# Gate and lin products in two pieces of 256 columns

**Trace summary.** How to read it: one execution, slowest core, us unless ns; L and a number is a source line. 1 busy time by engine, 2 the same in 40 slices (tenths; PEclk the granted TensorE clock), 3 DMA queues, 4 the chain that set the end, 5 groups by cost and what they waited for, 6 DMA issues and landing times.

```text
span 2862.3 us, 38058 instructions
## 1 busy us (share of the span) xinstructions
PE 2763.5 (97%) x12664; PEld 1259.9 (44%) x12664; DVE 1717.9 (60%) x4417; ACT 738.8 (26%) x1263; POOL 454.9 (16%) x516
## 2 busy tenths in 40 slices
PE   6758999999999999999999999999999999999999
PEld 2323444444444444444444444444444444444444
DVE  7767576574747557474755747475574747557411
ACT  5243322222222222222222222222222222212211
POOL 0001112121111212111121211112121111212111
PEclk9879999999999999999999999999999999999999
DMA  6424240110303011030302103030210303021110
GB/s 238 140 56 94 45 133 16 56 55 22 88 4 92 15 55 55 22 88 4 92 15 59 52 22 89 7 89 15 63 48 22 88 7 89 14 67 44 24 40 15
DMA packets 224666, 160.22 MB, mean 56 GB/s; under 512 B 175152, under 2 KB 176432, under 8 KB 221984
## 3 DMA queue, kind: packets, MB, share of 16 engines
q1 hardware_dynamic: 224544, 159.00, 19.7%
HBM read 83.27 MB, written 33.75 MB: 41 GB/s over the span
## 4 chain that ended last, share of the span: by engine, by line
PE 91%; DVE 4%; issue 1%; DMA 1%; ACT 1%; SPq 1%; POOL 0%; POOLq 0%; DVEq 0%; ACTq 0%
PE lin_ps L510 8%; PE lin_ps L511 8%; PE lin_ps L512 8%; PE gate_ps L510 7%; PE acc L535 7%; PE gate_ps L511 7%; PE gate_ps L512 7%; PE acc L536 7%; PE acc L537 7%; PE bank L510 7%; PE bank L511 7%; PE bank L512 7%; DMA xa<-in_L_attn_X 0%; PE bank L553 0%; DMA w<-in_L_attn_W_in 0%
## 5 line engine op out<-in xcount | busy, mean ns | idle before, releaser
L1407 POOL TENSOR_TENSOR hl<-hid,hl 128x512 f16<-128x512 f32 x256 | 309.9, 1211 | 1868.8 <-ACT hl L1247 1868.8
L1046 DVE SCALAR_TENSOR_TENSOR hid<-lin_ps,u,hid 128x512 f32<-128x512 f32 x256 | 192.0, 750 | 495.7 <-PE lin_ps L512 453.7
L510 PE MATMUL gate_ps<-h2t,w 128*128 128x512 f16 x1024 | 388.8, 380 | 7.7 <-DMA w<-xb 4.2
L510 PE MATMUL lin_ps<-h2t,w 128*128 128x512 f16 x1024 | 389.1, 380 | 6.8 <-DVE hid L1046 6.8
L511 PE MATMUL lin_ps<-h2t,w 128*128 128x512 f16 x1024 | 389.0, 380 | 0.0
L512 PE MATMUL lin_ps<-h2t,w 128*128 128x512 f16 x1024 | 388.9, 380 | 0.0
L511 PE MATMUL gate_ps<-h2t,w 128*128 128x512 f16 x1024 | 388.8, 380 | 0.0
L512 PE MATMUL gate_ps<-h2t,w 128*128 128x512 f16 x1024 | 388.7, 380 | 0.0
L535 PE MATMUL acc<-w2t,hl 128*128 128x512 f16 x1024 | 388.1, 379 | 0.5 <-DVE xb L1050 0.4
L536 PE MATMUL acc<-w2t,hl 128*128 128x512 f16 x1024 | 388.1, 379 | 0.0
L537 PE MATMUL acc<-w2t,hl 128*128 128x512 f16 x1024 | 388.1, 379 | 0.0
(11 more groups left out here) (244 smaller groups left out, 3530.0 us busy)
## 6 DMA issues: line engine op xcount, KB each, us to landing
xa<-in_L_attn_X SPq DMA_DIRECT2D x16, 1024.0 KB, 5.8
x_rows<-xa SPq DMA_DIRECT2D x64, 256.0 KB, 2.2
xb<-x_rows SPq DMA_DIRECT2D x16, 1024.0 KB, 5.9
block_out<-xb SPq DMA_DIRECT2D x64, 256.0 KB, 2.0
ca<-mod_rows SPq DMA_DIRECT2D x32, 256.0 KB, 4.7
sa<-mod_rows SPq DMA_DIRECT2D x32, 256.0 KB, 5.4
w<-in_L_ffn_W SPq DMA_DIRECT2D x8, 1024.0 KB, 7.6
w<-in_L_wmod SPq DMA_DIRECT2D x6, 1024.0 KB, 7.4
```

The lines of the kernel that those rows point to most:

```text
L510: pe.matmul(ps, lh, rh, start=k == 0, stop=False)
L1046: dve.scalar_tensor_tensor(hid[:], lin_ps[:], u13[:, J + j:J + j + 1], hid[:], ALU.mult, ALU.mult).then_inc(hid_done, 1)
L1407: pool.tensor_tensor(hl[:, j % 2, 1], hid[:], hl[:, j % 2, 0], ALU.subtract).then_inc(lo_done, 1)
```

**Old kernel.**

| what | before |
|---|---|
| time, median of 3 runs | 2865.16 us (2864.37 to 2866.11) |
| time of the profiled execution | 2864.42 us |
| its span | 2862.3 us |
| TensorE busy | 2763.5 us (97%), 12664 matmuls |
| weight loads | 1259.9 us (44%), 12664 loads |
| VectorE busy | 1717.9 us (60%) |
| ScalarE busy | 738.8 us (26%) |
| GpSimd busy | 454.9 us (16%) |

**Reference program.**

```python
h = _layernorm(x, axis=-1) * (1 + cb) + sb
up_gate = jnp.einsum('bsd,hd->bsh', x, W1)      # x is h here
up_lin = jnp.einsum('bsd,hd->bsh', x, W3)
hidden = jax.nn.silu(up_gate) * up_lin
hidden = fwht(hidden)                           # Walsh-Hadamard transform over the 2048
out = jnp.einsum('bsh,dh->bsd', hidden, W2)
x = x + gb * out
```

**Change tried.** Each gate and each lin product of 512 columns is made as two products of 256 columns, one after the other, in the two halves of the same PSUM bank. Each half has its own twelve matmuls, with the same weights, loaded again for the second half. The waits ahead of a product stay, and the signal comes after the last matmul of the second half.

```diff
-                    three(ps[:], [((w13[:, j, w, 0, c], w13[:, j, w, 1, c]), (h2t[:, 0, c], h2t[:, 1, c]))
-                                  for c in range(C)]).then_inc(filled, 1)
+                    for s0 in (0, S // 2):
+                        half = slice(s0, s0 + S // 2)
+                        ins = three(ps[:, half], [((w13[:, j, w, 0, c], w13[:, j, w, 1, c]), (h2t[:, 0, c, half], h2t[:, 1, c, half]))
+                                                  for c in range(C)])
+                    ins.then_inc(filled, 1)
```

**Forecast.** TensorE was taken to bound the kernel, busy throughout at full clock. Unchanged streaming plus 2.5 ns for each of 6144 products, 15 us, on 2865 us gave 2880 us, range 2867 to 2905.

**After the run.** The kernel now needs 0.79% more time.

| what | before | after |
|---|---|---|
| time, median | 2864.76 us, 4 runs (2860.16 to 2866.11) | 2886.36 us, 4 runs (2886.18 to 2887.25) |
| ratio | | 1.0079 (95% interval 1.0061 to 1.0096) |
| span of the profiled execution | 2862.3 us | 2885.1 us |
| matmuls, weight loads | 12664, 12664 | 18808, 18808 |
| weight loads busy | 1259.9 us (44%) | 1862.6 us (65%) |

The account below looks back on a forecast made before the run.

Parts of the forecast that it names:

- TensorE bounds the kernel and hides nothing of what is added: From 1000 to 2000 us TensorE is busy all 1000 us, so what its stream gains lands in the span.
- a step of 256 columns takes about 109 ns: In gate and lin, a 256-column piece streams about 108 ns; steps run 1 to 3 ns over half of 216.
- sixteen transposes: Nearest case in the trace, at 102.06 us: each has its own load, and matmul and load keep 109 ns each.
- The 2.5 ns more per product, 15 us in all: Estimate for two pieces against one gate or lin product, from 2 to 5 ns, 12 to 31 us over 6144.
- just fits, with little to spare: In gate and lin, a weight load of 0.10 us was to fit behind a 256-column piece of about 108 ns.
- the larger loss that was named for the case that it doesn't: If a load doesn't fit behind 108 ns and a step takes 115 ns: 86 us added, 2951 us; no own chance.
- 6144 more matmul starts and 6144 more weight loads: All that was called new in TensorE's stream; columns, streaming time, bank waits and signals were to stay.

Follow-up runs that it names:

- run 1: One load for both halves of a product, against the changed kernel, whose second half loads its weights again: 2915.91 us, ratio 1.0189.

**Why the prediction was right, and what it left out.**

The main cause of the 21.6 us is that each of the 6144 additional matmuls costs 2.5 ns for its start, 15.4 us in all; the rest is a gap at each jump back of TensorE's loop. With TensorE's loop over batches written out, so that no jump back disturbs the count, a batch takes 167.53 us with the pieces and 166.57 us without; 0.96 us over 384 products. Over all 6144 products that is 15.4 us, and the times of these two kernels, 2879.80 and 2863.28 us, lie 16.5 us apart. Point by point:

- That TensorE bounds the kernel and hides nothing of what is added held: from 1000 to 2000 us it was busy for 997 of 1000 us after the change, and nothing was given back elsewhere.
- That a step of 256 columns takes about 109 ns, read from sixteen transposes of that pace in the kernel before, held: 48 pieces took 5.24 us, 109.2 ns each. The 2.5 ns more per product, 15 us in all, was the right size. In part that was luck: the transposes stream 128 columns of f32, not 256 of f16, and no row showed that the two keep the same pace. The Trainium skill's page "TensorE: Matmul & The Clock Gate", section "Back-to-back issue gap", gives N/2.4 + 2.5 ns as the gap of an isolated matmul of N columns at full clock (estimates from it: 109.2 ns for 256 columns, 215.8 ns for 512), and about 131 ns a matmul of 512 columns in a stream of loads and matmuls. The trace agrees with the first, 109.2 and 215.8 ns, in a stream where each matmul has its load; the 131 ns differ from it, and the measurement decides.
- That the load of 98 ns "just fits, with little to spare", and the larger loss that was named for the case that it doesn't, had no force. With one load for both halves of a product and the loop written out, the kernel took 2878.93 us, with two loads 2879.80 us, and a batch took 167.53 us in both. At this length of piece the second load is free; the starts are not. The transposes had a sign of it: their loads took 140 ns each, more than a step of 109 ns, and the pace held.
- The step that failed is the list of what is new, "6144 more matmul starts and 6144 more weight loads". It left out that they are also 12288 more executed instructions, most of them in a loop that TensorE runs through thirteen times. A pass of the loop went from about 1550 matmuls and loads (9321 in 1000 us, 166.57 us a pass) to about 2320 (13808 in 1000 us, 168.12 us a pass), TensorE stood idle at the head of each of twelve passes, and each pass took eleven packets of instructions anew, where the loop of the kernel before took none. Writing the loop out took the time from 2886.36 to 2879.80 us, and a batch from 168.12 to 167.53 us. So the jumps cost 6.6 to 7.2 us; with the 15.4 us of the starts that is 22.0 to 22.6 us, against 21.6 us in the times and 22.8 us in the spans. The forecast of 2880 us is what the kernel takes without them, 2879.80 us. The range held the rest, but by luck: it was that wide for the price of a step, not for a jump.

The Trainium skill's page "Runtime: NRT & Kernel Launch", section "Instruction fetch mechanics", says that a taken branch whose target isn't in the current two-page window has to wait for a fetch of it, and gives TensorE room for 2048 instructions. The first of these agrees with the gaps at the jump and with the packets that the changed kernel took again. The second by itself doesn't tell which loop has to be fetched again: with gate alone in two pieces a pass holds about 1930 matmuls and loads (11337 in 1000 us, 170.65 us a pass), and with the few dozen waits and register steps of the code it stays under 2048, yet each of its passes took ten packets anew and had a stop of 2.2 us and more.

Why the gap is 0.6 us with about 2320 instructions in a pass and 2 us and more with about 1930 is open in part. At all twelve jumps of either kernel the stop ends 2.2 to 2.9 us after a packet of instructions starts; that it waits for this packet is argued from the times, not shown apart. In the changed kernel the packet starts 1.9 us before the last matmul of the pass, so most of its time passes behind work. With gate alone in two pieces some pieces of the new pass start at once, and a packet starts only about when the last of them does (0.3 us before it to 0.6 us after it), so nearly all of its time is idle. Why it comes so late there, whether by the place where the loop begins within a packet or by something else, was not tried.

**What to carry to other kernels.**

Where TensorE bounds a kernel, cutting a matmul in two costs one more start, 2.5 ns here, and the load of weights that lies behind a piece of 256 columns costs nothing more. In a loop, also count the instructions of a pass before adding to them: the price of a jump back to instructions that have to be fetched appears only in the "issue" rows at the head of the loop and in the packets of the instruction queue, and it doesn't grow evenly with the size of the change. Writing the loop out for that one engine is a quick test of it, 2886.36 to 2879.80 us here, and nothing (2863.28 against 2863.04 us) where no gap was there.

**What was not expected of the hardware.**

With gate alone in two pieces, half of the change, the kernel took 2913.03 us, 50 us over the kernel before and more than the whole change cost. At each jump back TensorE stood still for 2.2 to 3.1 us after a few pieces of the new pass. After nine of the twelve stops the granted clock fell as well: after one of 2.25 us it was 0.56 over 3.9 us, with 213.3 ns for a piece in place of 109.2. After the other three it stayed at 1.00. In the timeline, the batches with such a stop alone took 169.2 to 169.9 us, and those with the slower clock behind it 170.8 to 172.0; without a jump it would be 167.05 us, by estimate (166.57 us and 192 starts of 2.5 ns). So of the 3.6 us that a jump cost on average the larger part is the stop, and the slower clock the rest. And 213.3 ns is 256 columns at 1.2 GHz, one a cycle: at the lower clock nothing of the 2.5 ns of a start is to be seen.
